# Query stacking earlier, weight splits one pair ahead, loops written out, and another split of the last pair's conversions

**Trace summary.** How to read it: one execution, slowest core, us unless ns; L and a number is a source line. 1 busy time by engine, 2 the same in 40 slices (tenths; PEclk the granted TensorE clock), 3 DMA queues, 4 the chain that set the end, 5 groups by cost and what they waited for, 6 DMA issues and landing times.

```text
span 551.3 us, 15883 instructions
## 1 busy us (share of the span) xinstructions
PE 502.3 (91%) x5678; PEld 391.6 (71%) x5678; DVE 428.4 (78%) x752; ACT 376.1 (68%) x707; POOL 322.3 (58%) x289
## 2 busy tenths in 40 slices
PE   3887999899987998999889999998999897789997
PEld 3455768776885687868766778677867786665796
DVE  6798388788874887888756896989678869968774
ACT  3564877887785777877767788778877785326511
POOL 7484856785676566855775578557855775400000
PEclk8998999999998999999989999999999999999999
DMA  8948842214220514051303222323231310000000
GB/s 206 237 109 209 239 113 58 61 31 124 59 59 12 127 34 93 20 136 37 87 14 87 58 64 65 90 55 72 55 102 43 82 46 1 2 1 2 1 1 20
DMA packets 25197, 40.14 MB, mean 73 GB/s; under 512 B 4528, under 2 KB 9392, under 8 KB 25136
## 3 DMA queue, kind: packets, MB, share of 16 engines
q1 hardware_dynamic: 25136, 39.23, 28.9%
HBM read 13.79 MB, written 0.26 MB: 25 GB/s over the span
## 4 chain that ended last, share of the span: by engine, by line
PE 72%; DVE 16%; issue 6%; DMA 2%; ACT 2%; SPq 1%; DVEq 0%; POOL 0%; ACTq 0%
PE bank L1028 12%; PE bank L1043 11%; PE bank L1057 9%; PE bank L1119 9%; PE bank L1103 9%; PE bank L1104 8%; PE bank L1129 4%; DVE max_part L684 3%; PE bank L1314 3%; DMA v<-in_ctx_tail 2%; DVE v L722 2%; DVE q_both L731 2%; DVE q_both L728 1%; PE bank L1322 1%; PE bank L1259 1%
## 5 line engine op out<-in xcount | busy, mean ns | idle before, releaser
L477 POOL TENSOR_TENSOR probs_lo<-probs,probs_hi 128x512 f16<-128x512 f32 x244 | 285.2, 1180 | 144.0 <-ACT probs_hi L530 130.0
L525 ACT ACTIVATE probs<-bank 128x512 f32<-128x512 f32 x256 | 153.4, 599 | 82.6 <-PE bank L1104 61.9
L684 DVE TENSOR_REDUCE max_part<-bank 128x1 f32<-128x512 f32 x256 | 165.5, 683 | 14.9 <-PE bank L1057 14.9
L1103 PE MATMUL bank<-q_both,k_st 128*128 128x256 f16 x512 | 128.2, 277 | 21.4 <-DVE q_both L738 15.5
L530 ACT ACTIVATE probs_hi<-bank 128x512 f16<-128x512 f32 x232 | 138.5, 597 | 0.0
L1104 PE MATMUL bank<-q_both,k_st 128*128 128x256 f16 x512 | 128.1, 276 | 0.0
L1119 PE MATMUL bank<-v,probs_hi 128*128 128x129 f16 x1024 | 100.5, 222 | 6.1 <-DVE probs_hi L818 6.1
L1119 PEld LDWEIGHTS bank<-v,probs_hi 128*128 128x128 f16 x1024 | 77.1, 99 | 31.8 <-DVE probs_hi L818 9.3
L1057 PE MATMUL bank<-k_hi,q_pad 128*128 128x512 f16 x256 | 94.6, 379 | 1.7 <-DVE max_part L684 1.3
L1129 PE MATMUL bank<-v,probs_lo 128*128 128x65 f16 x1024 | 71.6, 193 | 0.6 <-POOL probs_lo L477 0.4
L1103 PEld LDWEIGHTS bank<-q_both,k_st 128*128 128x128 f16 x512 | 50.3, 98 | 28.5 <-DVE q_both L738 12.0
(11 more groups left out here) (177 smaller groups left out, 781.2 us busy)
## 6 DMA issues: line engine op xcount, KB each, us to landing
k_st<-k_hi SPq DMA_DIRECT2D x128, 128.0 KB, 2.4
k_st<-k_lo SPq DMA_DIRECT2D x64, 128.0 KB, 2.4
kv_raw<-in_w_kv SPq DMA_DIRECT2D x9, 256.0 KB, 2.7
w_sb<-in_w SPq DMA_DIRECT2D x1, 1280.0 KB, 12.7
q_raw<-in_w_q SPq DMA_DIRECT2D x9, 128.0 KB, 2.5
probs<-in_ctx_main SPq DMA_DIRECT2D x2, 512.0 KB, 7.2
probs<-in_ctx_tail SPq DMA_DIRECT2D x4, 256.0 KB, 9.0
v<-in_ctx_main SPq DMA_DIRECT2D x2, 512.0 KB, 11.9
```

The costliest lines, as they stand in the source:

```text
L477: pool.tensor_tensor(probs_lo[:, t % PROBS, :], probs[:, t % PROBS, :], probs_hi[:, t % PROBS, :], ALU.subtract).then_inc(lo_ready, 1)
L525: act.activation(probs[:, t % PROBS, :], score_b[t % 2][:, :], ACT.Exp).then_inc(probs_ready, 1)
L684: dve.tensor_reduce(max_part[:, j % 4, j // 4:j // 4 + 1], banks[j % len(banks)][:, :], AX_X, ALU.max).then_inc(max_taken, 1)
L1103: pe.matmul(o, k_st[:, one, sl], q_stack(odd)[:, one, :], start=True, stop=False)
```

**Starting point.**

| what | before |
|---|---|
| median of 3 runs | 550.81 us (547.9 to 552.45) |
| the profiled execution's own time / its span | 553.05 us / 551.3 us |
| TensorE (PE) busy | 502.3 us, 91% of the span |
| VectorE (DVE) busy | 428.4 us, 78% |
| ScalarE (ACT) busy | 376.1 us, 68% |
| GpSimd (POOL) busy | 322.3 us, 58% |
| chain that ended last, by engine | PE 72%, DVE 16%, issue 6% |

**Computes.**

```python
x = x + xattn(layernorm(x), ctx)       # x: 256x256, ctx: 4096x192
# xattn: q = x @ Wq, k = ctx @ Wk, v = ctx @ Wv, 16 heads of 64
# softmax(q k^T / 8) v, heads side by side, @ Wo + bo
x = x + attn(layernorm(x))             # 16 heads of 16, one shared k and v, causal
x = x + moe(layernorm(x))              # 8 experts, top 2, and 2 shared experts
```

**Modification.** The four copies of the query stack move from step 27 to steps 9 and 10. The split of the key weights for the next pair moves from its step 8 to step 27 of the pair before, that of the value weights from step 9 to step 6 of the first eight tiles. The loops of TensorE and VectorE become seven turns written out. In the last pair VectorE made all 24 high parts and every second low part; now it makes high and low part of every third tile, ScalarE the high parts of the others, GpSimd their low parts. The loops of ScalarE, GpSimd and the DMA queue stay.

```diff
-STACK_STEP = 27
+STACK_STEPS = (9, 10)
+K_SPLIT_STEP, V_SPLIT_STEP = 27, 6
+DVE_TURN = 3
...
+        def of_dve(t):
+            return (t - HEAD) % DVE_TURN == DVE_TURN - 1
...
# GpSimd, last pair
-            for t in range(HEAD, TILES, 2):
-                step(PAIRS - 1, t)
+            for t in range(HEAD, TILES):
+                if not of_dve(t):
+                    step(PAIRS - 1, t, last=True)
...
# ScalarE, behind the first exponential
-                if last:
+                if last and of_dve(t):
                     return
...
# VectorE, prepare
             def prepare(n, t, odd=0, former=True):
                 if t == Q_STEP:
-                    split_weights(n, 0, wk_split, former)
                     split_queries(n, former)
...
-                if former and t == K_STEP:
-                    split_weights(n, 2 * P, wv_split)
+                if former and t in STACK_STEPS:
+                    stack_queries(n, odd, STACK_STEPS.index(t))
...
-                if former and t == STACK_STEP:
-                    dve.wait_ge(scores_ready, (n - 1) * TILES)
-                    stack_queries(n, odd)
+                if former and t == K_SPLIT_STEP and n < PAIRS - 1:
+                    split_weights(n + 1, 0, wk_split, n * (CHUNKS + GROUPS) + CHUNKS)
...
-            def stack_queries(n, odd):
+            def stack_queries(n, odd, half):
                 to = q_stack(odd)
-                dve.wait_ge(q_taken, n * 2 + 2)
-                dve.tensor_copy(to[0:HD, A1:B2 + 1:2, :], q_nat[0:HD, :, :]).then_inc(q_stacked, 1)
-                dve.tensor_copy(to[HD:P, B1:B2 + 1:2, :], q_nat[HD:P, :, :]).then_inc(q_stacked, 1)
-                dve.tensor_copy(to[HD:P, A1, :], q_nat[0:HD, 0, :]).then_inc(q_stacked, 1)
-                dve.tensor_copy(to[0:HD, B1, :], q_nat[HD:P, 0, :]).then_inc(q_stacked, 1)
+                if half == 0:
+                    dve.wait_ge(q_taken, n * 2 + 2)
+                    if n > 1:
+                        dve.wait_ge(scores_ready, (n - 1) * TILES)
+                    dve.tensor_copy(to[0:HD, A1:B2 + 1:2, :], q_nat[0:HD, :, :]).then_inc(q_stacked, 1)
+                    dve.tensor_copy(to[HD:P, B1:B2 + 1:2, :], q_nat[HD:P, :, :]).then_inc(q_stacked, 1)
+                else:
+                    dve.tensor_copy(to[HD:P, A1, :], q_nat[0:HD, 0, :]).then_inc(q_stacked, 1)
+                    dve.tensor_copy(to[0:HD, B1, :], q_nat[HD:P, 0, :]).then_inc(q_stacked, 1)
...
# VectorE, first eight tiles of a pair (finish)
                 if t == 5:
                     take_transposed(p)
+                if t == V_SPLIT_STEP and p < PAIRS - 1:
+                    split_weights(p + 1, 2 * P, wv_split, (p + 1) * (CHUNKS + GROUPS))
                 if t == 7:
                     add_output(p)
...
# VectorE and TensorE (pe the same)
-            with dve.Fori(0, (PAIRS - 2) // 2) as i:
-                for odd in range(2):
-                    turn(i * 2 + odd, odd)
-            turn(PAIRS - 2, 0)
+            for p in range(PAIRS - 1):
+                turn(p, p % 2)
...
# VectorE, last pair
-            for t in range(HEAD, TILES):
+            for t in range(HEAD + DVE_TURN - 1, TILES, DVE_TURN):
                 n = (PAIRS - 1) * TILES + t + 1
                 dve.wait_ge(probs_ready, n)
                 dve.wait_ge(hi_weighed, n - PROBS)
                 wait_lo(dve, PAIRS - 1, t - PROBS, True)
-                dve.tensor_copy(probs_hi[:, t % PROBS, :], probs[:, t % PROBS, :]).then_inc(hi_ready, 1)
-                if t % 2 == 1:
-                    dve.wait_ge(hi_ready, n)
-                    dve.wait_ge(lo_weighed, n - PROBS)
-                    dve.tensor_tensor(probs_lo[:, t % PROBS, :], probs[:, t % PROBS, :], probs_hi[:, t % PROBS, :],
-                                      ALU.subtract).then_inc(lo_odd_ready, 1)
+                dve.tensor_copy(probs_hi[:, t % PROBS, :], probs[:, t % PROBS, :]).then_inc(hi_dve_ready, 1)
+                wait_hi(dve, PAIRS - 1, t, True)
+                dve.wait_ge(lo_weighed, n - PROBS)
+                dve.tensor_tensor(probs_lo[:, t % PROBS, :], probs[:, t % PROBS, :], probs_hi[:, t % PROBS, :],
+                                  ALU.subtract).then_inc(lo_dve_ready, 1)
```

More of the change, by code:

```diff
@@ L218, in build @@
         hi_ready, lo_ready = sem("hi_ready"), sem("lo_ready")
-        lo_odd_ready = sem("lo_odd_ready")
+        lo_dve_ready, hi_dve_ready = sem("lo_dve_ready"), sem("hi_dve_ready")
         hi_weighed, lo_weighed = sem("hi_weighed"), sem("lo_weighed")
@@ L286, in wait_lo, with wait_hi @@
                 engine.wait_ge(lo_ready, p * TILES + t + 1)
-            elif t % 2 == 0:
-                engine.wait_ge(lo_ready, p * TILES + HEAD + (t - HEAD) // 2 + 1)
-            else:
-                engine.wait_ge(lo_odd_ready, (t - HEAD) // 2 + 1)
+            elif of_dve(t):
+                engine.wait_ge(lo_dve_ready, (t - HEAD) // DVE_TURN + 1)
+            else:
+                engine.wait_ge(lo_ready, p * TILES + t + 1 - (t - HEAD) // DVE_TURN)
+        def wait_hi(engine, p, t, last):
+            if not last or t < HEAD:
+                engine.wait_ge(hi_ready, p * TILES + t + 1)
+            elif of_dve(t):
+                engine.wait_ge(hi_dve_ready, (t - HEAD) // DVE_TURN + 1)
+            else:
+                engine.wait_ge(hi_ready, p * TILES + t + 1 - (t - HEAD) // DVE_TURN)
         def q_stack(odd):
@@ L471, in _, with step @@
                     pool.wait_ge(v_lo_ready, g + 1)
-            def step(p, t, first=False):
-                pool.wait_ge(hi_ready, p * TILES + t + 1)
+            def step(p, t, first=False, last=False):
+                wait_hi(pool, p, t, last)
                 if not first:
@@ L622, in link, with split_weights @@
                 dve.wait_ge(dve_step, chain[0])
-            def split_weights(n, at, done, former=True):
+            def split_weights(n, at, done, made=None):
                 dve.wait_ge(kv_loaded, n * 16 + 16)
-                if former:
-                    dve.wait_ge(kv_ready, n * (CHUNKS + GROUPS))
+                if made is not None:
+                    dve.wait_ge(kv_ready, made)
                 sl = slice(at, at + 2 * P)
@@ L643, in _ @@
                                   ALU.subtract, ALU.mult).then_inc(xn_ready, 1)
-            split_weights(0, 0, wk_split, False)
-            split_weights(0, 2 * P, wv_split, False)
+            split_weights(0, 0, wk_split)
+            split_weights(0, 2 * P, wv_split)
             dve.wait_ge(xt_psum, 1)
@@ L787, in _ @@
             dve.wait_ge(consts, QK_CONSTS)
-            stack_queries(0, 0)
+            stack_queries(0, 0, 0)
+            stack_queries(0, 0, 1)
             stack_rows(0, 0)
@@ L797, in _ @@
             ins.then_inc(x_added, 1)
+            split_weights(1, 0, wk_split, CHUNKS + GROUPS)
+            split_weights(1, 2 * P, wv_split, CHUNKS + GROUPS)
             def turn(p, odd):
@@ L1093, in scores @@
             def scores(p, odd, t, first=False, last=False):
-                if not first or t >= 2:
-                    pe.wait_ge(probs_ready if last and t - 2 >= HEAD else hi_ready, p * TILES + t - 1)
+                if last and t - 2 >= HEAD and of_dve(t - 2):
+                    pe.wait_ge(probs_ready, p * TILES + t - 1)
+                elif not first or t >= 2:
+                    wait_hi(pe, p, t - 2, last)
                 if t % 8 == 0:
@@ L1105, in scores, with weigh_hi @@
                 ins.then_inc(scores_ready, 1)
-            def weigh_hi(p, t, first=False):
-                pe.wait_ge(hi_ready, p * TILES + t + 1)
+            def weigh_hi(p, t, first=False, last=False):
+                wait_hi(pe, p, t, last)
                 if t % GROUP == 0:
@@ L1166, in weigh @@
             def weigh(p, t, last=False):
-                weigh_hi(p, t - HI_LAG)
+                weigh_hi(p, t - HI_LAG, last=last)
                 weigh_lo(p, t - LO_LAG, last)
@@ L1205, in _ @@
                 weigh(PAIRS - 1, t, True)
-            weigh_hi(PAIRS - 1, TILES - 2)
-            weigh_hi(PAIRS - 1, TILES - 1)
+            weigh_hi(PAIRS - 1, TILES - 2, last=True)
+            weigh_hi(PAIRS - 1, TILES - 1, last=True)
             for t in range(TILES - LO_LAG, TILES):
```

**Outcome.** Run time went down by 4.5%.

The changed kernel takes 527.36 us (median of 4 runs, 525.78 to 530.34), the kernel before in the same series 549.65 us: 22.3 us less. The ratio is put at 0.9551 (95% interval 0.9503 to 0.9598); that of the two medians is 0.9594, near the upper end of the interval. The profiled execution took 527.35 us, its span is 525.6 us.

A forecast was written before the change was run, and what follows sets the result against it. TensorE was taken to bound the seven turns. From 550.8 us, 13.2 (copies), 8.9 (loops) and 4.8 (last pair) come off, giving 523.9; 1.5 us added for possible delays gives 525.4 us, range 518 to 535.

The forecast's parts named there:

- The stack copies: Step 27 of each turn: TensorE's 13.2 us wait for the four copies goes once they run at steps 9 and 10.
- nothing else would take over the wait: Stack rows at step 27: no other work would hold TensorE up there, so about 13 us go.
- The weight splits: Steps 9 and 10: VectorE has room for the copies because the weight splits leave those steps; no separate size given.
- allowance of 1.5 us for late maxima: Steps 9 to 12: 1.5 us added because the moved copies may delay key halves and row maxima.
- The loops: Two turns behind a jump back, 59.10 and 58.80 against 54.50 us: written out, their extra 8.9 us should go.
- the rest of the 8.9 us: Turns behind a jump: what the 5.3 us wait for issue leaves of 8.9 us is the lower clock (0.97).
- The rival: Written-out code: both engines wait 2.7 us for instructions every half turn, 14 times, giving 563 us; slower by over 1%: 0.03.
- The last pair: Last pair's 24 tiles: VectorE sets the pace at 26.8 us; by thirds 2.75 us per three tiles, 22 us, 4.8 less.
- GpSimd's price: Last pair: GpSimd's two subtractions per three tiles take 2.5 us, by its 1,254 ns each.

**Why the prediction was right, and where its terms were off.**

The time, 527.36 us, came within 2 us of the 525.4 us predicted. The mechanisms were right; the closeness is in part luck, as the terms for the copies and the last pair were 3.2 and 1.4 us too large, while 1.5 us had been added for late row maxima and the kernel before measured 1.2 us less in the series of the result. The main cause is that TensorE, which bounds the seven turns, lost two kinds of stops in them. Its wait for the last copies into the query stack fell from 13.2 to 3.2 us, and its stop at the loop's jump, 5.3 us in two turns and the lower clock behind it, is gone; the faster last pair is a third, smaller part. The turns became 18.9 us shorter and the last pair 3.4 us, 22.3 us together, as the medians fell from 549.65 to 527.36 us.

**The stack copies: mechanism right, term too large (13.2 us predicted, 10.0 us measured).** TensorE does wait for what VectorE has between the negated maxima and the stack rows: with the copies put back there beside the key split, the wait was 4.3 us a turn (one execution, 559.8 us), where 3.9 us of copies and 2.5 us of split less a slack of about 1.95 us give 4.4 us. The prediction had said that nothing else would take over the wait; this is the step that failed. The same change puts the key split for the next pair, 2.5 us on VectorE, where the copies had been, and in the six turns that have one TensorE still waits 0.5 us; the last turn, without one, takes 52.4 us and has no such wait. I had read the split only as work that leaves steps 8 and 9, and not as work that arrives at step 27.

**The weight splits: right that they must leave steps 8 and 9.** The prediction gave VectorE room for the copies because the splits leave those steps. With the splits back there and the copies beside them, the kernel took 535.6 us and its seven turns 5.4 us more: TensorE waited 1.2 us in each, 8.4 us in all, for a row maximum that VectorE reached late. So neither move is worth its gain alone, and their effects don't add: with loops and last pair changed, the copies moved without the splits leave 8.4 us of waits, the splits moved without the copies 27.9 us, and both moved leave 3.2 us and, once, 1.2 us. That the allowance of 1.5 us for late maxima is near the 1.2 us of the first turn is chance: the wait appears where the four copies fall beside GpSimd's subtractions and take long (3.07 us in that turn, 2.58 us and 0.70 us of split with the splits put back), and was absent where they took 1.01 us, in the other turns, or 1.98 us, in the first turn of another execution. Nor would the split be free elsewhere in the turn: at step 20, the one other place tried for it alone, TensorE waited 0.9 us for maxima in each of six turns, and the seven turns lasted 2.6 us more. VectorE, 42.5 us busy in a turn of 52.9 us, looks idle by its share, but at these steps TensorE waits for what stands ahead in its order of work.

**The loops: right (8.9 us predicted).** The prediction took all that the turns behind a jump lasted longer than a plain one, the stop of TensorE and the lower clock behind it. The two turns behind a jump fell from 59.10 and 58.80 us to the length of the others. With TensorE's loop put back alone the stops came back, 5.4 us in two, and the kernel took 540.3 us, 12.9 us below the kernel before on its chip in place of 22.3 us; with VectorE's loop put back alone it took 528.8 us, so the cost was TensorE's alone. That the rest of the 8.9 us was the clock is borne out: in an execution whose clock stayed at 1.00 the two turns took 2.3 and 2.5 us more than that run's plain turn of 53.5 us, against 4.6 and 4.3 us over a plain turn before, at 0.97. The size of this part varies with the execution, and with it the time by some microseconds. What the stopped TensorE waited for is named by no row. The Trainium skill, in "Runtime: NRT & Kernel Launch", section "Instruction fetch mechanics", says that a taken branch to a target outside the current window of fetched instructions makes the engine wait for a fetch. The stop at TensorE's jump agrees with that, but no run here shows the fetch. The rival, that the written-out code would itself wait for instructions at many places, didn't come: TensorE's waits in the turns hold no issue row any more.

**The last pair: mechanism right, term too large (4.8 us predicted, 3.4 us measured).** VectorE had set the pace there; with its conversions put back alone the stretch was 31.3 us again, against 27.9 us. The prediction took 26.8 us for the 24 tiles before and 22 us after, 2.75 us per three tiles. The steady part came out nearly so: ScalarE begins its exponentials at 438.49 and, twelve tiles later, at 449.56 us, 2.77 us per three. From the first to the last of the 24 tiles' exponentials lie 25.2 us before and 21.8 us after. Two things make most of the missing 1.4 us. Some 0.6 us were never there to gain, since the first two tiles before passed in 1.6 us and only the later ones at VectorE's 2.2 us per two. Some 0.5 us were lost at the beginning, where VectorE's first two conversions took 1.45 and 1.22 us beside GpSimd (the third took 0.43 us) and the first nine tiles 8.8 us in place of 8.3.

GpSimd's price was too low as well. Its two subtractions were taken at 2.5 us per three tiles, from 1,254 ns; in the changed kernel one took 1,400 ns in the mean:

```profile
L491 POOL TENSOR_TENSOR probs_lo<-probs,probs_hi 128x512 f16<-128x512 f32 x17 | 23.3, 1400 | 0.6 <-ACT probs_hi L545 0.6
```

The last twelve ran without a pause in 17.32 us, 2.89 us per three tiles, and so fell behind the exponentials; in these 24 tiles this cost little, as the time from the last exponential to the products behind the pair stayed at 3.5 us (3.4 us before). That GpSimd would set the pace of a longer stretch is an estimate that no run tests.

**What to carry to other kernels.**

When a change takes work out of the stretch ahead of a wait, look in the same diff for what moves into that stretch, and take the wait as what the helper engine does there beyond its slack (here about 1.95 us), not as on or off. Moves on a busy helper engine don't add up: price them together, because room at the new place may exist only when another piece has left it, and because the same copy can take four times as long where it falls beside GpSimd's work. A hardware loop is paid for on the engine that bounds the kernel, and there by the stop at each jump and by the clock behind it; on VectorE, which has 1.75 us of idle time at the jump, it cost nothing.

**What the runs showed of the hardware.**

The same copies of 64 x 512 and 64 x 256 half-precision elements took 1.24, 1.14, 0.22 and 1.16 us at step 27 of one turn, and 0.28, 0.29, 0.22 and 0.22 us at steps 9 and 10. Around the old place GpSimd subtracts nearly without a pause (its next subtractions begin at 156.29 us), around the new one it has gaps; its timelines, of the kernel before and of the changed one:

```profile
152.38 3.56 POOL L477 TENSOR_TENSOR probs_lo<-probs,probs_hi 128x512 f16<-128x512 f32 x3 [1.17 <-ACT probs_hi L530]
```

```profile
115.60 1.15 POOL L491 TENSOR_TENSOR probs_lo<-probs,probs_hi 128x512 f16<-128x512 f32 x1
117.40 1.16 POOL L491 TENSOR_TENSOR probs_lo<-probs,probs_hi 128x512 f16<-128x512 f32 x1 [0.65 <-ACT probs_hi L545]
119.27 1.16 POOL L491 TENSOR_TENSOR probs_lo<-probs,probs_hi 128x512 f16<-128x512 f32 x1 [0.71 <-ACT probs_hi L545]
```

The fast copies lie in the gaps (116.75 to 117.40 and 118.56 to 119.27 us) but for their first 0.06 us, and the fast third copy at the old place, begun at 156.12 us, begins in the gap ahead of 156.29 us. The slow ones begin while GpSimd subtracts: the second of the kernel before, begun at 154.95 us, ends at 156.09 us, just after the end of GpSimd's three subtractions at 155.94 us. The Trainium skill, in "SBUF — State Buffer", section "Who interferes with whom", says that a VectorE copy in a two-port mode and a GpSimd operation exclude each other for the whole of an instruction; these durations agree with it, though no row names the mode. So moving the copies also made them shorter, in these turns from 3.76 to 1.01 us, which I had not counted. The gain hangs on where they fall: in the first turn of the changed kernel they still took 3.07 us.

After the stop at the loop's jump TensorE's clock fell late. In the kernel before, the windows of one stop, of the 1.4 us behind it and of the next 3.3 us, in the columns of the windows above, are:

```profile
169.30:172.10 2.80, 0.04 (x2) 0.00 (x0) 1.26 (x1) 0.81 (x2) 2.30 (x2) 1.00 0.18 47
172.10:173.50 1.40, 1.39 (x8) 1.08 (x9) 0.00 (x0) 0.67 (x2) 0.00 (x0) 1.00 0.05 12
173.50:176.80 3.30, 3.30 (x18) 1.90 (x17) 1.52 (x4) 1.50 (x3) 1.33 (x2) 0.51 0.00 0
```

TensorE stood still for 2.8 us, worked 1.4 us at full clock (2.4 GHz), and then 3.3 us at half of it (0.51, the lower level of 1.2 GHz), though it was busy all the time. By estimate that costs about 1.6 us (3.3 us at half speed). The clock fell behind the second stop too (0.73 for 1.5 us, then 0.57 for 3.0 us). It happens in some executions and not in others: the same kernel with TensorE's loop had a mean clock between 0.975 and 0.997 over the span in four runs, and spans between 541.6 and 534.9 us, the shortest at the highest clock.
